# Feed-forward by four groups of node tiles, with the x2 transposes inside attention and x2 and b2 added by TensorE

**Trace summary.** The page is one execution under the profiler, slowest core; times in us unless marked ns, Lnnn a source line. Parts: engine busy times, 40 slices in busy tenths (PEclk is TensorE's granted clock), DMA queues, the critical chain, the costliest instruction groups (busy, mean ns, idle before and its releaser), DMA issues.

```text
span 365.1 us, 4947 instructions; the slowest of 8 cores (361.6 to 365.1 us)
## 1 busy us (share of the span) xinstructions
PE 320.3 (88%) x1639; PEld 228.5 (63%) x1639; DVE 227.0 (62%) x758; ACT 190.2 (52%) x413; POOL 87.1 (24%) x128
## 2 busy tenths in 40 slices
PE   1789999999889998799988999799998879888882
PEld 1756666666434545586476979666766755666752
DVE  1886888744778766812154374790248585899766
ACT  3166667664387552424535455454223146989750
POOL 0655676542000000200000010020011160055542
PEclk9999999999999999899999999989999987999997
DMA  7999000000000000000000000000000035500001
GB/s 180 292 324 333 19 0 1 3 0 0 0 2 1 0 0 1 2 0 0 2 0 0 3 0 0 2 1 0 2 1 0 2 84 133 131 0 2 3 3 57
DMA packets 4681, 14.43 MB, mean 40 GB/s; under 512 B 816, under 2 KB 1456, under 8 KB 4272
## 3 DMA queue, kind: packets, MB, share of 16 engines
q1 hardware_dynamic: 4656, 14.12, 13.4%
HBM read 10.45 MB, written 0.52 MB: 30 GB/s over the span
## 4 chain that ended last, share of the span: by engine, by line
PE 71%; DVE 16%; issue 4%; ACT 3%; POOL 3%; DMA 2%; SPq 0%; DVEq 0%; ACTq 0%; POOLq 0%
PE PS L412 9%; PE PS L1287 8%; PE PS L1363 7%; PE PS L1304 7%; PE PS L348 6%; PE PS L350 6%; PE PS L349 6%; PE PS L364 3%; PE PS L1376 3%; DVE ST L304 3%; DMA X<-in_x 2%; PE PS L1519 2%; PE PS L356 2%; POOL RSTD L318 2%; PE PS L1470 2%
## 5 line engine op out<-in xcount | busy, mean ns | idle before, releaser
L412 PE MATMUL PS<-powers 128*128 128x512 f32 x208 | 66.0, 445 | 8.1 <-DVE powers L468 3.3
L318 POOL TENSOR_TENSOR RSTD<-VE,MHALF 128x4 f32<-128x4 f32 (+2 forms) x26 | 28.3, 1087 | 113.3 <-DVE NMEAN L313 113.3
L412 PEld LDWEIGHTS PS<-powers 128*128 128x128 f32 x208 | 38.5, 193 | 26.4 <-issue 9.7
L348 PE MATMUL PS<-mats,hnL 128*128 128x512 f32 x88 | 41.9, 477 | 3.1 <-DVE hnL L1011 1.5
L617 ACT ACTIVATE GA<-PS,GB 128x128 f32<-128x128 f32 (+3 forms) x72 | 27.4, 425 | 29.0 <-PE PS L1376 16.6
L349 PE MATMUL PS<-mats,hnH 128*128 128x512 f32 x88 | 35.5, 404 | 0.0
L350 PE MATMUL PS<-mats,hnH 128*128 128x512 f32 x88 | 35.5, 403 | 0.0
L337 ACT ACTIVATE hn<-XR,NBIAS,RSTD 128x128 f32<-128x128 f32 x56 | 22.9, 484 | 21.2 <-POOL NBIAS L327 21.2
L927 DVE BATCH_NORM_STATS2 bst<-H 128x6 f32<-128x512 f32 x32 | 20.6, 685 | 19.4 <-ACT H L573 19.4
L468 DVE CAST powers<-PS 128x512 fp32r<-128x512 f32 x26 | 17.9, 687 | 21.1 <-PE PS L412 21.0
L1287 PE MATMUL PS<-aggS,W 128*128 128x512 f32 x64 | 30.0, 594 | 0.0
(11 more groups left out here) (237 smaller groups left out, 604.6 us busy)
## 6 DMA issues: line engine op xcount, KB each, us to landing
XR<-in_x SPq DMA_DIRECT2D x7, 512.0 KB, 14.8
W<-in_blocks SPq DMA_DIRECT2D x1, 3008.0 KB, 28.1
powers<-qk SPq DMA_DIRECT2D x12, 128.0 KB, 2.3
mats<-qk SPq DMA_DIRECT2D x12, 128.0 KB, 2.3
adjT<-in_adjT SPq DMA_DIRECT2D x1, 1024.0 KB, 6.7
adjN<-in_adjN SPq DMA_DIRECT2D x1, 1024.0 KB, 13.5
ROW<-in_rows SPq DMA_DIRECT2D x1, 704.0 KB, 19.0
X<-in_x SPq DMA_DIRECT2D x1, 512.0 KB, 8.9
```

Source lines behind the costliest of these rows:

```text
L318: g.tensor_tensor(ln_of(RSTD, j), ln_of(VE, j), MHALF[:, 0:LN_TILES[j]], ALU.pow).then_inc(ln_rstd, 1)
L348: t.matmul(ps, low[:, m, :], matH[:, m, :], start=start and m == 0, stop=False)
L412: last = t.matmul(bank(EIG[n % 2]), eig_src(s)[:, m, r * P:(r + 1) * P], eig_src(s)[:, m, :], start=m == 0, stop=m == NT - 1)
```

**Old kernel.**

| | us |
|---|---|
| median of 3 runs | 366.55 (366.3 to 367.22) |
| profiled execution, its own time | 366.87 |
| span in it, slowest core (core 2) | 365.1 |
| spans of the 8 cores in it | 361.6 to 365.1 |
| TensorE busy in 350 to 357 of the span | 6.31 of 7.00 |
| TensorE busy in 357 to 366 | 1.05 of 9.00 |
| VectorE busy in 357 to 366 | 5.07 of 9.00 |
| ScalarE busy in 357 to 366 | 0.00 of 9.00 |

**Reference program.**

```python
def _L3_gnn_ref(x, L, adjacency, Wc, bc, ..., Wo, bo, g2, be2, W1, b1, W2, b2, g3, be3):
    ...
    attn = jax.nn.softmax(scores, axis=-1)
    o = jnp.einsum('bhnm,bhmd->bhnd', attn, v)
    o = o.transpose(0, 2, 1, 3).reshape(B, N, D)
    o = o @ Wo + bo
    x2 = _layernorm(x1 + o, g2, be2)
    m = jax.nn.gelu(x2 @ W1 + b1, approximate=False) @ W2 + b2
    return _layernorm(x2 + m, g3, be3)
...
h = jnp.maximum(_layernorm(x, axis=-1), 0.0)
x = x + _L3_gnn_ref(h, adj, adj, ...)
return x
```

**Change tried.** The feed-forward works on four groups: graph 0's four tiles, and of graph 1 two tiles, one and one. The transpose of each x2 tile is made beside a later tile's transposed sums, and one ScalarE copy keeps both; the last two tiles have a transpose and a copy of their own. The first layer of graph 0 is issued within attention's turn 13. TensorE adds b2 (by a product with a row of ones) and x2 (by a product with the identity) to the second layer's bank, so GpSimd no longer makes x2 + b2. VectorE makes x2 of the last two tiles, and takes the last normalization's moments from PSUM. ScalarE normalizes the first two groups; GpSimd applies gain and residual to graph 0, VectorE does it for group 1, and the last two groups stay on VectorE. The last turn's transposes go to banks 2 and 3, the Gelu table is loaded at the end of attention, and the four stores are one for each group.

```diff
-LN_TILES = [2 * NT] * PAIRS + [NT] * (4 * OWN) + [1] * (NT * OWN) + [NT] * OWN
+FF_GROUPS = ((0, 0, NT), (1, 0, 2), (1, 2, 1), (1, 3, 1))
+FF_WIDE = 2
+FF_FIRST = ((0, 0), (1, 0)), ((2, 0), (2, 2 * P)), ((0, 0), (0, P)), ((3, 0), (1, 0))
+FF_SECOND = 5, 4, 6, 7
+
+LN_TILES = [2 * NT] * PAIRS + [NT] * (4 * OWN) + [1] * (NT * OWN) + [n for _, _, n in FF_GROUPS]
...
-KEPT_BY_DVE = [q for q in range(TURNS) if q % 2 == 1]
+KEPT_BY_DVE = [(q, 1) for q in range(TURNS) if q % 2 == 1 or q == TURNS - 2]
+X2_BY_DVE = 2
...
-                for k in range(OWN):
-                    for half in range(2):
-                        rows = slice(NT // 2 * half, NT // 2 * (half + 1))
-                        sp.wait_ge(m_out, 2 * k + half + 1)
-                        sp.dma_start(out[:, k, rows], Z[:, k, rows]).then_inc(stored, 16)
-                sp.wait_ge(stored, 16 * 2 * OWN)
+                for g in (1, 0, 2, 3):
+                    k, rows = FF_GROUPS[g][0], ff_tiles(g)
+                    if g == 0:
+                        sp.wait_ge(m_first, 1)
+                    else:
+                        sp.wait_ge(m_out, g)
+                    sp.dma_start(out[:, k, rows], Z[:, k, rows]).then_inc(stored, 16)
+                sp.wait_ge(stored, 16 * len(FF_GROUPS))
...
-                    a.activation(RF[:, tile % 2, :], bank(6 + tile % 2)[:, P:2 * P], ACT.Copy).then_inc(at_rf, 1)
+                    if tile < 2:
+                        a.activation(XT[:, tile, :], bank(side_bank(tile))[:, P:2 * P], ACT.Copy).then_inc(at_rf, 1)
+                    else:
+                        if tile >= 2:
+                            act.wait_ge(at_o, tile - 1)
+                        a.activation(XT[:, tile % 2:tile + 1:tile - tile % 2, :], bank_tiles(side_bank(tile))[:, 1:3, :], ACT.Copy).then_inc(at_rf, 1)
+
+                def probs_copied(q, h):
+                    act.wait_ge(at_t, 2 * q + h + 1)
+                    a.activation(PT[:, q % PT_TURNS, h, :], bank(turn_bank(q, h)), ACT.Copy).then_inc(at_pa, 1)
...
+                    load_table(ACT.Gelu)
+                    sums_kept(TILES - 2)
+                    probs_copied(TURNS - 1, 0)
+                    sums_kept(TILES - 1)
+
+                def gelu(g):
+                    k, n = FF_GROUPS[g][0], FF_GROUPS[g][2]
+                    for h in range(2):
+                        act.wait_ge(m_w1, 2 * g + h + 1)
+                        a.activation(tiles(gF[:, k, h, :])[:, ff_tiles(g), :], ff_first(g, h).rearrange("p (t d) -> p t d", t=n), ACT.Gelu,
+                                     bias=col("L3_b1", h)).then_inc(m_g, 1)
+
+                def x2_T_kept(g):
+                    act.wait_ge(m_t, g - FF_WIDE + 1)
+                    a.activation(x2_T(g), PS[:, FF_SECOND[g], P:2 * P].unsqueeze(1), ACT.Copy).then_inc(m_xF, 1)
+
+                def normalized(g):
+                    act.wait_ge(ln_bias, LN_OUT + g + 1)
+                    for i in range(FF_GROUPS[g][2]):
+                        last = a.activation(Z1[:, FF_GROUPS[g][0], FF_GROUPS[g][1] + i, :], ff_second(g)[:, i, :], ACT.Identity,
+                                            bias=ln_of(NBIAS, LN_OUT + g, i), scale=ln_of(RSTD, LN_OUT + g, i))
+                    last.then_inc(m_norm, 1)
 
                 def feedforward():
-                    for k in range(OWN):
-                        act.wait_ge(m_t, k + 1)
-                        a.activation(hF[:, k, :], bank(ff_bank(k, 0)), ACT.Copy).then_inc(m_xF, 1)
-                        if k == 0:
-                            sums_kept(TILES - 1)
-                        for h in range(2):
-                            act.wait_ge(m_w1, 2 * k + h + 1)
-                            a.activation(gF[:, k, h, :], bank(ff_bank(k, 1 + h)), ACT.Gelu, bias=col("L3_b1", h)).then_inc(m_g, 1)
+                    gelu(0)
+                    gelu(1)
+                    for g in (2, 3):
+                        x2_T_kept(g)
+                        gelu(g)
+                    for g in range(FF_WIDE):
+                        normalized(g)
...
-                for k in range(OWN):
-                    pool_rstd(pool, LN_OUT + k)
+                for i in range(TILES - X2_BY_DVE, TILES):
+                    pool_rstd(pool, LN_X2 + i)
+                for i in range(len(FF_GROUPS)):
+                    pool_rstd(pool, LN_OUT + i)
+                pool.wait_ge(m_norm, 1)
+                g.tensor_tensor(Z1[:, 0], Z1[:, 0], row4("L3_g3"), ALU.mult).then_inc(m_gain, 1)
+                pool.wait_ge(m_gain, 1)
+                g.tensor_tensor(Z[:, 0], Z1[:, 0], X[:, 0], ALU.add).then_inc(m_first, 1)
...
+                def probs_copied(q, h):
+                    dve.wait_ge(at_t, 2 * q + h + 1)
+                    if q >= PT_TURNS:
+                        dve.wait_ge(at_pv, (q - PT_TURNS) // 2 + 1)
+                    v.tensor_copy(PT[:, q % PT_TURNS, h, :], bank(turn_bank(q, h))).then_inc(at_pd, 1)
+
+                def x2_gain(tile):
+
+                    k, j = tile // NT, tile % NT
+                    dve.wait_ge(ln_moments, LN_X2 + tile + 1)
+                    v.scalar_tensor_tensor(Z1[:, k, j, :], Z[:, k, j, :], MV[:, LN_AT[LN_X2 + tile], 0:1], row("L3_g2"),
+                                           ALU.subtract, ALU.mult).then_inc(x2_mul, 1)
+
+                def x2_row(tile):
+
+                    k, j = tile // NT, tile % NT
+                    dve.wait_ge(x2_mul, tile - (TILES - X2_BY_DVE) + 1)
+                    dve.wait_ge(ln_rstd, LN_X2 + tile + 1)
+                    v.scalar_tensor_tensor(x1[:, k, j, :], Z1[:, k, j, :], ln_of(RSTD, LN_X2 + tile), row("L3_be2"),
+                                           ALU.mult, ALU.add).then_inc(q_last, 1)
...
                 def attention():
-                    for q in range(TURNS):
-                        if q + 2 < TURNS:
-                            mask_scores(q + 2)
+                    for q in range(TURNS - 2):
+                        mask_scores(q + 2)
                         if q % 2 == 1 and q >= 3:
                             output(q // 2 - 1)
-                        if q in KEPT_BY_DVE:
-
-                            dve.wait_ge(at_t, 2 * q + 2)
-                            if q >= PT_TURNS:
-                                dve.wait_ge(at_pv, (q - PT_TURNS) // 2 + 1)
-                            v.tensor_copy(PT[:, q % PT_TURNS, 1, :], bank(5)).then_inc(at_pd, 1)
+                        for h in range(2):
+                            if (q, h) in KEPT_BY_DVE:
+                                probs_copied(q, h)
                         if q % 2 == 1:
                             sums(q // 2)
                         elif q >= 4:
                             projected(q // 2 - 2)
+                    projected(TILES - 3)
+                    probs_copied(TURNS - 2, 1)
+                    sums(TILES - 1)
+                    probs_copied(TURNS - 1, 1)
+                    output(TILES - 2)
                     projected(TILES - 2)
+                    x2_gain(TILES - 2)
                     output(TILES - 1)
+                    x2_row(TILES - 2)
                     projected(TILES - 1)
-
-                    tile = Z1[:, OWN - 1, NT - 1, :]
-                    dve.wait_ge(ln_moments, LN_X2 + TILES)
-                    step(v.scalar_tensor_tensor(tile, Z[:, OWN - 1, NT - 1, :], MV[:, LN_AT[LN_X2 + TILES - 1], 0:1], row("L3_g2"),
-                                                ALU.subtract, ALU.mult))
-                    dve.wait_ge(ln_rstd, LN_X2 + TILES)
-                    v.scalar_tensor_tensor(x1[:, OWN - 1, NT - 1, :], tile, ln_of(RSTD, LN_X2 + TILES - 1), row("L3_be2"),
-                                           ALU.mult, ALU.add).then_inc(q_last, 1)
+                    x2_gain(TILES - 1)
+                    x2_row(TILES - 1)
...
+                def ff_moments(g):
+                    dve.wait_ge(m_w2, g + 1)
+                    dve_moments(dve, LN_OUT + g, lambda i: ff_second(g)[:, i, :])
+
+                def ff_last(g):
+
+                    k, j = FF_GROUPS[g][0], FF_GROUPS[g][1]
+                    dve.wait_ge(ln_moments, LN_OUT + g + 1)
+                    step(v.scalar_tensor_tensor(Z1[:, k, j, :], ff_second(g)[:, 0, :], MV[:, LN_AT[LN_OUT + g], 0:1], row("L3_g3"), ALU.subtract, ALU.mult))
+                    dve.wait_ge(ln_rstd, LN_OUT + g + 1)
+                    v.scalar_tensor_tensor(Z[:, k, j, :], Z1[:, k, j, :], ln_of(RSTD, LN_OUT + g), X[:, k, j, :], ALU.mult, ALU.add).then_inc(m_out, 1)
+
+                def ff_wide(g):
+
+                    k, rows, n = FF_GROUPS[g][0], ff_tiles(g), FF_GROUPS[g][2]
+                    dve.wait_ge(m_norm, g + 1)
+                    step(v.tensor_tensor(Z1[:, k, rows], Z1[:, k, rows], row("L3_g3").unsqueeze(1).to_broadcast([P, n, D]), ALU.mult))
+                    v.tensor_tensor(Z[:, k, rows], Z1[:, k, rows], X[:, k, rows], ALU.add).then_inc(m_out, 1)
 
                 def feedforward():
```

(221 more changed lines are left out.)

10 lines of the change are left out of this document (1 added, 9 removed).

**Estimate beforehand.** The chain from the last attention tile to the last store bounds the time: last Gelu 358.0, normalizations to 360.9, VectorE to 363.3, GpSimd to 366.7, store 2.3, span 369.0 (3.9 longer). Predicted 370.4 us, range 367.3 to 372.3.

**After the run.** The edit cost 2.0% of the run time.

The changed kernel is slower: 374.26 us against 366.61 us, a ratio of 1.0197 (95% interval 1.016 to 1.0234), or some 7.2 us.

What follows compares the result with a forecast made beforehand.

Steps and rivals of the forecast that it cites:

- the mechanism of the tail: Behind the last Gelu: ScalarE normalizes six tiles, VectorE finishes groups 1 to 3, GpSimd finishes graph 0 at 366.7 us.
- the feed-forward's middle: Graph 0's second layer at about 351.5 us, then groups 1 to 3 alternating between TensorE and ScalarE; last Gelu at 358.0.
- graph 0's second layer: On TensorE behind tile 7's projection, which waits for VectorE's moments of tile 6: start about 351.5 us, no gain.
- ScalarE's six normalizations: After the last Gelu, with scale and bias: 0.48 us each, 2.9 us, to 360.9 us.
- last group's moments: VectorE finishes groups 1 and 2 and takes group 3's moments, about 0.8 us each, to 363.3 us.
- last operation on rows: GpSimd takes group 3's power, then graph 0's two 128x512 operations, 1.3 us each: 3.4 us, to 366.7 us.
- VectorE's 0.69 us addition: The addition of x2, counted among the work that the change removes: 0.69 us.
- The transpose added to each tile: In attention: may lose 0.1 us per tile.
- The tail's own terms: After the last Gelu: normalizations 2.9 us, VectorE to 363.3 us, GpSimd 3.4 us, store 2.3 us.
- The last store: From the last operation on rows to the span's end: the same 2.3 us as before, to 369.0 us.

Runs made afterwards that it cites:

- GpSimd's order alone: GpSimd's two 128x512 operations for graph 0 moved ahead of group 3's power, against the changed kernel; 370.58 us, ratio 1.0104 to the kernel before.
- the three-group kernel: Graph 1's last two tiles joined into one group of two, against the changed kernel, tail order kept; 372.42 us, ratio 1.0153 to the kernel before.

**Why the prediction was wrong.**

It said slower, by 3.9 us to 370.4, and the kernel is slower by some 7.2 us (374.26 us, ratio 1.0197). The direction was right, and so was the mechanism of the tail. The step that failed is the size of the feed-forward's middle: the estimate, "by the products and copies of before", that the last Gelu ends at 358.0, 45.3 us after the first weighted value. It ended at 47.7. TensorE was busy for 6.78 of the 7.52 us from the start of graph 0's second layer to that of the last Gelu, and TensorE's additions of x2 and b2, which the change puts there, had no term in the prediction. The table counts each from the first weighted value on (before 312.7 us, after 314.9 us on the profiled slowest cores).

| us from the first weighted value | before | predicted | after |
|---|---|---|---|
| graph 0's second layer starts | 38.2 | 38.8 | 39.6 |
| last Gelu ends (graph 1's before, group 3's after) | 44.1 | 45.3 | 47.7 |
| ScalarE's six normalizations end | | 48.2 | 49.8 |
| last group's moments are there | 47.7 | 50.6 | 52.1 |
| last operation on rows ends | 50.1 | 54.0 | 55.6 |
| span ends | 52.4 | 56.3 | 58.6 |

- **The main cause of the slower kernel, the new tail, was seen.** ScalarE normalized graph 0 and group 1 only behind the last Gelu (2.22 us together), VectorE finished groups 1 and 2 ahead of the last group's moments, and GpSimd turned to graph 0's two operations of 128x512 (1.35 and 1.26 us) only behind the last group's power. From the last Gelu to the span's end it is 58.6 - 47.7 = 10.9 us after, 8.3 before. With ScalarE normalizing graph 0 one group earlier and GpSimd finishing it ahead of the last two powers, and no other edit, the stretch fell from 58.6 to 55.1 us: 3.5 of the 6.2 us lost on a core whose clock held, and more than the 2.6 by which this part had grown, since GpSimd's and VectorE's work of graphs 0 and 1 now lies in part beside the last groups' products. GpSimd's order alone gave 1.9.
- **The middle was undersized by 1.6 us.** The prediction gave 38.8 to 45.3 us, 6.5, to graph 0's second layer, groups 1 to 3 and the last Gelu; they took 8.1. By the starts of the rows this is 1.8 us of graph 0's second layer, 1.8 of group 1's first layer and addition, 0.6 for the transpose and copy of group 2, 2.76 from the first layer of group 2 to that of group 3, and 1.15 to the end of the last Gelu. The prediction took the groups to alternate between TensorE and ScalarE; in the 2.76 us TensorE was busy for 2.39, also with group 1's second layer. It counted VectorE's 0.69 us addition as removed and gave nothing to TensorE's additions in its place, 1.09 us for group 1 and 0.81 for group 2 by the lengths of their rows. It did not itemize its 6.5 us, and no run moved these two additions, so their share of the 1.6 is open. With groups 2 and 3 joined, the last Gelu came 1.7 us earlier and the stretch was 1.1 us shorter; that run also puts group 1's second layer and group 2's addition behind the last first layer, and what each part gives was not separated.
- **Graph 0's second layer came 0.8 us later than predicted.** It was put behind the last projection, rightly, which waited 1.64 us for VectorE. But the 1.6 us in which TensorE adds x2 and b2 for graph 0, again without a term in the prediction, stood ahead of the last tile's weighting. With that addition behind the next projection the weighting started about 1.0 us sooner and the stretch fell from 58.6 to 57.6 us. The half of graph 0's first layer ahead of turn 14 (1.02 us) stands ahead of the last turns too; what it costs was not tried.
- **The transpose added to each tile** costs about what was said: attention goes from 5.17 to 5.28 us for a tile, by the starts of the weighting (328.24 and 333.41 us before, 335.82 and 341.10 after).
- **The tail's own terms** came out near, and their sum nearer by luck: 10.9 us from the last Gelu to the span's end, 11.0 predicted, with two errors of 0.7 us that cancel. Six normalizations took 2.22 us and not 2.9: the row's 0.48 us is one instruction's length, and such instructions start some 0.35 us apart (the first at 362.5, the sixth at 364.2). The profile before shows the overlap too: its group of 32 has 482 ns for one, and 13.1 us busy, or 0.41 each. The last store took 3.0 us and not 2.3; 384 KB go out behind GpSimd's last operation, where it was 128. SyncE issues the stores of groups 2 and 3 behind graph 0's; this order was not tried another way.
- **The clock was not foreseen.** On four of the eight profiled cores TensorE's clock fell to half (0.54 granted in three us of one of them) behind the 1.64 us wait ahead of the last projection, and the stretch was 1.2 to 1.7 us longer on these. The time is that of the slowest core, so this is a likely part of the distance between the 6.2 us on a core whose clock held and the 7.2 us of the ratio; how much, these runs don't say.

With both the tail's order and the addition mended the kernel took 369.05 us, 1.0075 of the time before, and the stretch 54.2 us. The change's removals (graph 1's four-tile transposes and copies, VectorE's sum with x2 + b2) do not make up for what then remains, 1.8 us: 1.2 us of it stand in attention, between the first and the last weighting, and the rest behind it.

**What to carry to other kernels.**

Where several engines finish a kernel, write down for each one what stands ahead of its last piece of work: here GpSimd held 2.6 us of work that could have started earlier, behind a power that another engine had yet to feed. Splitting rows into smaller groups pays only where the engine that makes them has time to spare: here TensorE was busy for 2.39 of the 2.76 us between the first layers of two groups of one tile, and with the two joined the last Gelu came 1.7 us earlier. Work that a change moves to another engine needs a term of its own in the sum. Products that fill no one's wait go where their engine stands idle, not ahead of the work that the idle engines wait for: graph 0's addition, so moved, gave 1.0 us.

**What the hardware showed that was not expected.**

- VectorE's product and sum of two SBUF operands of 128x256 took 0.42 us each in the changed kernel, and 1.08 and 1.37 us with GpSimd's order changed, where a GpSimd operation of 128x512 had begun just ahead; each ended 0.3 us after GpSimd's end. GpSimd's own were no slower (1.26 and 1.32 us, against 1.35 and 1.26). The Trainium skill, "SBUF — State Buffer", section "Who interferes with whom", says that a VectorE instruction with two SBUF inputs and a GpSimd instruction that reads SBUF exclude each other, and that the later one waits for all of the earlier. The trace agrees: each of VectorE's two ended only after GpSimd's, though by 0.3 us, which is less than the 0.42 it took in the changed kernel.
- TensorE's clock fell to half on 4 of 8 cores of the changed kernel and on 5 of 8 of the three-group kernel, each time behind the wait of 1.64 us ahead of the last projection; one instruction of the second layer took up to 423 ns there and 275 ns elsewhere. In the two kernels in which the tail's order alone was changed, with the same wait, no core's clock fell there, nor in the two in which graph 0's addition took up most of it and 0.7 us of waiting was left. So the clock fell on 9 of 32 cores with the wait and on none of 16 with the shorter one; as two kernels with the wait showed it on none of their 16 cores, this doesn't show that the wait brings the fall, and what decides between the cores stays open.
